# Query norms ahead of the split decays, feed-forward work begun inside the last attention iterations, last chunk in halves

**Trace summary.** The page is one execution under the profiler, slowest core; times in us unless marked ns, Lnnn a source line. Parts: engine busy times, 40 slices in busy tenths (PEclk is TensorE's granted clock), DMA queues, the critical chain, the costliest instruction groups (busy, mean ns, idle before and its releaser), DMA issues.

```text
span 1764.9 us, 40803 instructions; the slowest of 8 cores (1753.8 to 1764.9 us)
## 1 busy us (share of the span) xinstructions
PE 1651.5 (94%) x13108; PEld 950.1 (54%) x13108; DVE 1305.2 (74%) x2233; ACT 1110.5 (63%) x1589; POOL 587.2 (33%) x316
## 2 busy tenths in 40 slices
PE   2699999999999999579999999999999999999997
PEld 2477777777778777334444444444444444444443
DVE  5477678997767898577867778686777868777673
ACT  2456666666666666476766667666666766666662
POOL 4255655555565555312122221222212122221210
PEclk9799999999999999789999999999999999999999
DMA  9688666656666655633333333332333333333321
GB/s 301 197 227 232 174 176 170 163 157 174 169 174 176 167 159 161 203 96 106 128 95 115 102 122 113 102 126 93 123 102 117 116 100 117 99 125 106 105 86 62
DMA packets 175922, 248.68 MB, mean 141 GB/s; under 512 B 65888, under 2 KB 119040, under 8 KB 175584
## 3 DMA queue, kind: packets, MB, share of 16 engines
q1 hardware_dynamic: 175200, 245.73, 47.0%
q0 software_dynamic: 512, 0.35, 0.1%
HBM read 172.61 MB, written 64.88 MB: 135 GB/s over the span
## 4 chain that ended last, share of the span: by engine, by line
PE 83%; DVE 4%; issue 4%; SPq 4%; DMA 3%; ACT 2%; DVEq 0%; ACTq 0%
PE PY L777 24%; PE PH L768 24%; PE PYW L806 6%; PE PA L568 6%; PE PA L578 5%; PE PC L568 4%; PE PB L578 4%; SPq L336 3%; DMA W2Q<-Wg 1%; DMA scr_att<-GO 1%; PE PC L598 1%; PE PB L598 1%; PE PB L638 1%; PE PB L641 1%; PE PS L605 1%
## 5 line engine op out<-in xcount | busy, mean ns | idle before, releaser
L768 PE MATMUL PH<-W1Q,XNT 128*128 128x512 fp8e4 x2048 | 451.2, 381 | 13.4 <-DVE XNT L1120 12.0
L777 PE MATMUL PY<-W2Q,HQF 128*128 128x512 fp8e4 x2048 | 455.4, 381 | 5.0 <-DVE HQF L1105 5.0
L768 PEld LDWEIGHTS PH<-W1Q,XNT 128*128 128x128 bf16 x2048 | 201.2, 98 | 258.3 <-issue 19.5
L777 PEld LDWEIGHTS PY<-W2Q,HQF 128*128 128x128 bf16 x2048 | 201.1, 98 | 249.0 <-issue 9.3
L549 POOL TENSOR_TENSOR ATN<-ATBB,RR 128x1024 bf16<-128x1024 bf16 x32 | 60.8, 1901 | 558.5 <-DVE RR L1167 558.5
L1081 DVE SCALAR_TENSOR_TENSOR HG<-PH,A1ALL,B1BC 128x1024 f32<-128x1024 f32 x128 | 163.7, 1279 | 20.6 <-PE PH L768 20.0
L1423 ACT ACTIVATE HQI<-HG,QS 128x1024 int8<-128x1024 f32 x128 | 136.6, 1137 | 45.5 <-DVE QS L1176 45.5
L1088 DVE TENSOR_REDUCE HMX<-HG 128x1 f32<-128x1024 f32 x128 | 155.0, 1211 | 0.3 <-issue 0.3
L1414 ACT ACTIVATE DUMPB<-HG 128x1024 bf16<-128x1024 f32 x128 | 135.3, 1057 | 25.9 <-ACT HG L1408 24.8
L1408 ACT ACTIVATE HG<-HG 128x1024 f32<-128x1024 f32 x128 | 134.8, 1053 | 20.3 <-DVE HG L1081 19.7
L561 POOL TENSOR_TENSOR XB<-X,B2BC 128x1024 f32<-128x1024 f32 x32 | 75.3, 2354 | 214.6 <-DVE YOUT L1194 214.6
(11 more groups left out here) (186 smaller groups left out, 2697.1 us busy)
## 6 DMA issues: line engine op xcount, KB each, us to landing
X<-x SPq DMA_DIRECT2D x64, 512.0 KB, 4.9
WST<-w1t SPq DMA_DIRECT2D x64, 512.0 KB, 4.9
WST<-w2t SPq DMA_DIRECT2D x64, 512.0 KB, 4.1
scr_hq<-HQI SPq DMA_DIRECT2D x128, 128.0 KB, 1.8
HQS<-scr_hq SPq DMA_DIRECT2D x128, 128.0 KB, 3.0
y<-YOUT SPq DMA_DIRECT2D x32, 512.0 KB, 2.7
scr_g<-GO SPq DMA_DIRECT2D x32, 256.0 KB, 3.4
QZ<-QT SPq DMA_DIRECT2D x64, 128.0 KB, 6.0
```

The lines of the kernel that those rows point to most:

```text
L768: m = e.matmul(PH[pr % 2][:, ns * 512:(ns + 1) * 512], XNT[c % 2][:, kt, :], W1Q[:, lo:lo + 512], start=(kt == 0), stop=(kt == 7))
L777: m = e.matmul(PY[:, ns * 512:(ns + 1) * 512], HQF[:, kt, :], W2Q[:, kt * E + ns * 512: kt * E + (ns + 1) * 512], start=(kt == 0), stop=(k ...
```

**Old kernel.**

| what | value |
|---|---|
| median of 3 runs (lowest to highest) | 1766.64 us (1764.99 to 1767.26) |
| profiled execution: its own time | 1766.47 us |
| profiled execution: span of the slowest core (core 1) | 1764.9 us |
| spans of all 8 cores | 1753.8 to 1764.9 us |
| PE busy | 1651.5 us, 94% of the span |
| DVE busy | 1305.2 us, 74% |
| ACT busy | 1110.5 us, 63% |
| share of PE in the chain that ended last | 83% |
| PE idle before `PH<-W1Q,XNT`, whole span | 13.4 us |
| bias load `B1BC` (2048 KB): issue to landing | 10.8 us |

**Task.**

```python
xn = layernorm(x)
# attention: l_mat is the causal decay matrix exp(cum_log_i - cum_log_j)
q, k = l2norm(xn @ Wq), l2norm(xn @ Wk)          # per head
scores = einsum('bhid,bhjd->bhij', q, k) * l_mat
out = rms_norm(scores @ v) * rms_w
att = out * silu(xn @ Wg) @ Wo
# feed-forward: rows quantized to 8 bits, weights to -1, 0, 1
def bitlinear(x, w, b):
    xn = rmsnorm(x)
    return activation_quant(xn) @ weight_quant(w).T + b
ffn = bitlinear(gelu(bitlinear(xn, w1, b1)), w2, b2)
return x + att + ffn
```

**Modification.** Five things move. In the attention loop, the matmuls that sum the squares of the queries (`s_pqn`) stand ahead of the transposition of the split decays (`STG`) and no longer wait for the copy of its result (`s_lt`); the copy of the next chunk's turned rows (`rows`) stands one weight step earlier. The normalization and quantization of feed-forward chunk 0 go from iterations 32 and 33 to iterations 31 and 32 on VectorE and ScalarE, its transposition and its first product `hidden(0, 0)` into iteration 32 on TensorE, and those of chunk 1 into iteration 33, so that its turned rows come behind the second bias of chunk 0; the bias rows are loaded in iteration 32, ahead of the last two weight pieces, in place of iteration 33. In iteration 32 VectorE's last two weight steps stand behind the masking. For chunk 31 of the feed-forward loop, the scales are made ahead of the turned attention rows. The last quarter of the last chunk's product, its closing update and its store are done in two halves of 512 columns. The small tiles of the quantization (`XQS`, `XQT`, the columns in `BCOL`) are declared earlier, so they get other addresses.

```diff
--- before.py
+++ after.py
...
+        def store_x(c):
+            e.wait_ge(s_xq, c + 1)
+            e.dma_start(out=sXQ[c * C:(c + 1) * C, :], in_=XQI[:]).then_inc(d_xw, 16)
+
+        def load_xq(c):
+            e.wait_ge(d_xw, 16 * c)
+            if c >= 2:
+                e.wait_ge(s_xqt, c - 1)
+            for q in range(4):
+                e.dma_start(out=XQS8[32 * q:32 * q + 32, :].rearrange("t (g w) -> t g w", g=4),
+                            in_=blocks(sXQ, c, 256, q)).then_inc(d_xr, 16)
...
+            if c == NCH:
+                e.wait_ge(s_g, NCH)
+                e.dma_start(out=B1BC[:], in_=dB1.broadcast_to([128, FF])).then_inc(d_bias, 16)
+                e.dma_start(out=B2BC[:], in_=dB2.broadcast_to([128, E])).then_inc(d_bias, 16)
+            if c == NCH + 1:
+                store_x(1)
+                load_xq(1)
             if 1 <= c <= NCH:
                 load_w(4 * c - 2)
             if 1 <= c <= NCH:
                 load_w(4 * c - 1)
-            if c == NCH + 1:
-                e.wait_ge(s_g, NCH)
-                e.dma_start(out=B1BC[:], in_=dB1.broadcast_to([128, FF])).then_inc(d_bias, 16)
-                e.dma_start(out=B2BC[:], in_=dB2.broadcast_to([128, E])).then_inc(d_bias, 16)
...
+        for h in range(2):
+            hf = slice(512 * h, 512 * h + 512)
+            e.wait_ge(s_yout, NCH + h)
+            e.dma_start(out=dy[T - C:T, hf], in_=YOUT[(NCH - 1) % 2][:, hf]).then_inc(d_y[(NCH - 1) % 2], 16)
...
+
+
+        def hidden(c, pr):
+            n = 4 * c + pr
+            if n == 0:
+                e.wait_ge(s_xnt, NCH + 1)
+                e.wait_ge(s_wt, 32)
+            elif n == 1:
+                e.wait_ge(s_p, 2 * NCH)
+            else:
+                e.wait_ge(s_hb, n - 1)
...
+            if c == NCH:
+                e.wait_ge(s_xqb, 8)
+                e.wait_ge(s_e, 2 * a + 1)
+                turn(PAT, XN, 8, s_tx)
             if c < NCH:
                 if c == 0:
                     for p in range(2):
@@ -721,9 +754,14 @@
                 else:
                     e.wait_ge(s_e, 2 * a + 1)
                 plain(PA, WG, c, s_g, (s_xnt, c + 2) if c + 1 < NCH else None)
-                e.wait_ge(s_stg, c + 1)
+                e.wait_ge(s_qsq, c + 1)
                 e.wait_ge(s_cc, c + 1)
                 e.wait_ge(s_kn, c + 1)
+                for f in range(8):
+                    m = e.matmul(PT[:, 64 + 2 * f:66 + 2 * f], SQ[:, f * 128:(f + 1) * 128],
+                                 ONP[:], start=True, stop=True)
+                m.then_inc(s_pqn, 1)
+                e.wait_ge(s_stg, c + 1)
                 if c == 0:
                     e.wait_ge(s_rdz, 1)
                 turn(PTT, STG, 2, s_tl)
@@ -738,39 +776,23 @@
                 scores(PB, a, 0)
                 e.wait_ge(s_e, 2 * a + 2)
                 scores(PC, a, 1)
-            if c < NCH:
-                e.wait_ge(s_qsq, c + 1)
-                e.wait_ge(s_lt, c + 1)
-                for f in range(8):
-                    m = e.matmul(PT[:, 64 + 2 * f:66 + 2 * f], SQ[:, f * 128:(f + 1) * 128],
-                                 ONP[:], start=True, stop=True)
-                m.then_inc(s_pqn, 1)
+            if c == NCH:
+                hidden(0, 0)
...
+            if b == NCH - 1 and q == 3:
+                for ns in range(2):
+                    for kt in range(24, 32):
+                        m = e.matmul(PY[:, ns * 512:(ns + 1) * 512], HQF[:, kt, :],
+                                     W2Q[:, kt * E + ns * 512: kt * E + (ns + 1) * 512],
+                                     start=False, stop=(kt == 31))
+                    m.then_inc(s_py, 1)
+                return
...
+            if c < NCH:
+                for q in range(0 if c else 1, 4):
                     hidden(c, q)
...
             if c == NCH + 1:
-                top(0)
+                top(1)
...
-            if c == NCH:
+            if c == NCH - 1:
                 step(e.tensor_mul(RRA[:], MV[:, 1:2 * NCH:2], RSA[:]))
                 own()
                 e.tensor_mul(RRA[:], RRA[:], RSA[:]).then_inc(s_m2, 1)
...
             if c == NCH:
+                integers()
+            if c == NCH - 1:
                 e.wait_ge(s_r2, 1)
                 e.tensor_mul(RRA[:], RRA[:], RSA[:]).then_inc(s_rra, 1)
...
+            if 1 <= c < NCH - 1:
+                rows(c + 1)
             weights(c, 1)
             if c == 0:
                 project(2)
                 project(3)
-            if c + 1 < NCH:
-                rows(c + 1)
+                rows(1)
             if 0 <= a < NCH:
                 decayed(a, 0)
-            weights(c, 2)
-            weights(c, 3)
+            if c == NCH:
+                rows(NCH)
+            else:
+                weights(c, 2)
+                weights(c, 3)
...
+            if c == NCH:
+                weights(c, 2)
+                weights(c, 3)
...
-            if c == NCH + 1:
-                integers()
-                rows(NCH)
+            if c == NCH - 1:
+                top(0)
...
+            if b < NCH - 1:
+                e.scalar_tensor_tensor(out=YOUT[b % 2][:], in0=PY[:], scalar=A2[b % 2][:],
+                                       in1=XB[b % 2][:], op0=OP.mult, op1=OP.add).then_inc(s_yout, 1)
+                return
+            for h in range(2):
+                e.wait_ge(s_py, 4 * b + 4 + h)
+                hf = slice(512 * h, 512 * h + 512)
+                e.scalar_tensor_tensor(out=YOUT[b % 2][:, hf], in0=PY[:, hf], scalar=A2[b % 2][:],
+                                       in1=XB[b % 2][:, hf], op0=OP.mult, op1=OP.add).then_inc(s_yout, 1)
...
-            if first:
-                top(1)
             if not last:
                 largest(c, 0)
+            if first:
+                turned_x(1)
...
-            if not first:
+            if not first and c != NCH - 1:
                 turned_att(b)
             if not last:
                 scales(c)
-            if c + 1 < NCH:
+            if c == NCH - 1:
+                turned_att(b)
+            if not first and not last and c + 1 < NCH:
                 turned_x(c + 1)
             if c + 2 < NCH:
                 top(c + 2)
...
-                e.wait_ge(s_rra, 2)
-                e.wait_ge(s_g, NCH)
+                e.wait_ge(s_rra, 1)
+                e.wait_ge(s_q, NCH)
...
+            if c == NCH:
+                rounded(0)
             if c == NCH + 1:
-                centred(0)
+                centred(1)
...
             if c == NCH + 1:
-                rounded(0)
-            if c == NCH:
+                rounded(1)
+            if c == NCH - 1:
...
+            if c == NCH - 1:
+                centred(0)
...
-            if first:
-                centred(1)
             if not last:
                 gelu(c, 1)
-            if first:
-                rounded(1)
...
```

More of the change, by code:

```diff
@@ L159, in build_program @@
     XQI = sbB("XQI", [128, E], I8)
+    XQS = sbB("XQS", [128, E // 4], I32)
+    XQT = sbB("XQT", [128, E // 4], I32)
+    bcoln = ["xmx", "tx", "ru", "qx", "mxh", "ssh", "m2h", "sqm", "r2h", "t1", "rm2"]
+    BCOL = {n: sbB("b_" + n, [128, 1]) for n in bcoln}
     B1BC = sbB("B1BC", [128, FF])
@@ L165, in build_program @@
     HSS = [sbB("HSS%d" % i, [128, 4]) for i in range(2)]
-    bcoln = ["xmx", "tx", "ru", "qx", "mxh", "ssh", "m2h", "sqm", "r2h", "t1", "rm2"]
-    BCOL = {n: sbB("b_" + n, [128, 1]) for n in bcoln}
     QS2 = [sbB("QS2_%d" % i, [128, 1]) for i in range(2)]
@@ L175, in build_program @@
     HQT = sbB("HQT", [128, FF // 4], I32)
-    XQS = sbB("XQS", [128, E // 4], I32)
-    XQT = sbB("XQT", [128, E // 4], I32)
     ATS = sbB("ATS", [128, E], BF16)
@@ L336, in load_p, with blocks @@
             e.dma_start(out=slot(n), in_=dw[i * 128:(i + 1) * 128, :]).then_inc(d_stg[n % 16], 16)
+        def blocks(scratch, r, w, j):
+            return scratch[r * C:(r + 1) * C, j * w:(j + 1) * w].rearrange("(g t) w -> t g w", g=4)
+        def store_x(c):
[8 more added lines that the diff above has]
+                            in_=blocks(sXQ, c, 256, q)).then_inc(d_xr, 16)
         load_x(0)
@@ L409, in sp @@
                         in_=sWo[i * 128:(i + 1) * 128, :]).then_inc(d_wo, 16)
-        def blocks(scratch, r, w, j):
-            return scratch[r * C:(r + 1) * C, j * w:(j + 1) * w].rearrange("(g t) w -> t g w", g=4)
         def store_y(b):
@@ L431, in sp @@
                                 in_=blocks(sHQ, b, 1024, q)).then_inc(d_hr, 16)
-            if c + 1 < NCH:
-                e.wait_ge(s_xq, c + 2)
-                e.dma_start(out=sXQ[(c + 1) * C:(c + 2) * C, :], in_=XQI[:]).then_inc(d_xw, 16)
+            if 1 <= c < NCH - 1:
+                store_x(c + 1)
             if b >= 1:
@@ L438, in sp @@
                 load_xb(c + 2)
-            if c + 1 < NCH:
[L440 to L445, removed]
+            if 1 <= c < NCH - 1:
+                load_xq(c + 1)
             if b >= 0:
@@ L457, in sp @@
```

(23 more changed lines are left out.)

**Outcome.** Run time went down by 0.69%.

The changed kernel takes 0.9931 of the time before, with a 95% interval of 0.9913 to 0.9948: about 12.2 us less than the 1765.82 us measured beside it, or some 1753.6 us. The ratio rests on its undisturbed runs, of 1752.60 and 1753.49 us; two of its four runs had one die at a granted clock of about 0.81 (2038.61 and 2050.41 us), so the plain median of all four says nothing.

What follows compares the result with a forecast made beforehand. The prediction took TensorE to set the pace in all three places. It credited 7 us in attention, 11 at the hand-over and 2 at the end: 20 us off 1766.6, or 1746.5 us, range 1735 to 1757.

Steps and rivals of the forecast that it cites:

- Attention, forecast 7 us: Attention loop: waits on the turned decays' copy (11.0 us) and turned rows (3.9 us) go; 7 of 14.9 us credited.
- Hand-over, forecast 11 us: From attention to feed-forward: earlier quantization and first product let the first down-projection start sooner; 11 us credited.
- the chain that begins with the first bias step: Hand-over: bias, gelu, scales, quantization, transposition still gate the first down-projection; it starts some 9 to 13 us sooner.
- the bias load ahead of the last weight pieces only uses up the gain: Hand-over: the bias load, 10.8 us to land, uses up the gain from moving two weight steps behind the masking.
- the first product fills a hole ahead of the last attention output: Hand-over, TensorE: the first chunk's first product, about 4 us, fills a hole before the last attention output.
- the second chunk's input lands while the first chunk's products run: Hand-over: the second chunk's input, for which TensorE idled 12.00 us, lands during the first chunk's products, so products follow on.
- The rival that the chain sets the hand-over whatever the weights do: Hand-over, bias-load-behind experiment's rival: scales, quantization, transposition and row loading set it; within 1 us of changed kernel; no chance given.
- End, forecast 2 us: Kernel end: last wait of 5.00 us shortens by about 1.2 us, halved closing update hides 0.8 us; together 2.
- The strongest way to a slower end: Last two iterations: VectorE and ScalarE delayed about 15 us, norm wait returns whole at the masking; then about 1771 us.

**Why the time fell by 12 us and not by 20.**

The forecast was 1746.5 us, within 1735 to 1757 us, as 7 us from attention, 11 us from the hand-over and 2 us from the end. It came out at 0.9931 of before (0.9913 to 0.9948), about 1753.6 us: the direction held, the range held with 3 us to spare, and of the 20 us some 8 were missing, about 7 of them in the hand-over. By hand-over is meant the stretch from the copy of the last chunk's gate to the first matmul with the second feed-forward weights (the down-projection). The main cause is that 2.5 MB of bias rows were put ahead of the last two weight pieces in the DMA queue: with these rows put behind the pieces and nothing else changed, the hand-over took 63.1 us in place of 67.4 us in the mean over the cores.

The kernel is faster because TensorE, which sets the pace, waits less in three places while its work is unchanged (1651.5 us busy before and after). With only the query norms and the turned rows moved, the kernel took 0.9972 of before, 4.9 us less. With only the hand-over moved, it took 0.9978, 3.9 us less. The closing part shows in the stretch from the first down-projection to the end, 976.5 us after 978.7 us in the mean over the cores, 2.2 us; against the two runs that left this part as it was (978.1 and 978.4 us) it is 1.6 to 1.9 us. No run timed it by itself.

*Attention, forecast 7 us.* The step was that the wait on the copy of the turned decays (11.0 us in 500 us) and the one on the turned rows (3.9 us) go, and that part comes back at the masking, because VectorE is heavily loaded. The mechanism was right, and the measured 4.9 us, with an interval of 2.5 to 7.4 us, cannot be told from the 7. The first wait vanished and the second halved, and 4.2 us came back on the query norms' reader, which stands right behind the masking on VectorE, and 2.2 us on the gate's copy on ScalarE.

*Hand-over, forecast 11 us.* This term failed in size: it brought 3.9 us by itself (2.1 to 5.7 us), and in the mean over the cores the stretch went from 71.4 to 67.4 us. The forecast let the chain that begins with the first bias step start 9 to 13 us sooner. Counted from the last gate copy it started 6.1 us sooner (27.7 us after 33.8 us); with the bias load behind the weight pieces it started 11.1 us sooner (22.7 us). So the bias load took 5 of these 11 us, and the chain, which grew by 2.1 us, took 2 more; 4 were left. Three statements stood behind the term.

- That the bias load ahead of the last weight pieces only uses up the gain from moving two weight steps behind the masking. It cost far more. ScalarE's wait for the weight piece grew from 1.1 to 6.9 us in the mean of the cores, and the stretch from the last gate copy to the last attention output from 22.3 to 28.0 us. With the bias load put behind the weight pieces and nothing else changed, that stretch was 23.1 us and the kernel took 0.9909 of before, 3.9 us less than the whole change; with the load at its place but cut from 2.5 to 1.0 MB, the stretch was 22.2 us and the ratio 0.9914. That is the main reason why the hand-over brought 4 us and not 11. The forecast had the price in the profile, a landing time of 10.8 us, but set it off against two weight steps on VectorE. ScalarE, whose program goes through that weight piece, has no such slack: behind it stand the second exponential, the second scores, the masking, the last output, and the centring of chunk 1's rows.
- That the first product fills a hole ahead of the last attention output. The hole was there (5.60 us of TensorE's waiting), but in front of the second scores, and the product stands behind them. With the product moved ahead of those scores, the last output came 3.4 us earlier, but the kernel took 0.9928 of before, which cannot be told from the whole change: on VectorE the first bias step stood behind the masking, and that behind the late weight piece.
- That the second chunk's input lands while the first chunk's products run, so that the products of both follow each other. That held for two of chunk 1's four: five products ran on end from 734.03 to 751.50 us. Then TensorE waited 13.05 us, where it had waited 12.02 us before. The third product of chunk 1 waits for chunk 1's first bias step, which reads its PSUM buffer out. That step writes into `HG`, and its quarter of `HG` is free once the first quantization of chunk 0 has ended, at about 756.6 us; it ran at 763.20 us, since on VectorE it stands behind the largest value of chunk 2's rows, which waited 5.49 us for ScalarE's centring behind all four quantizations. What an earlier bias step would bring, no run shows. The forecast also had the chain of bias, gelu, scales, quantization and transposition gate the first down-projection. The change started the chain earlier, but from the first bias step to the first down-projection it grew from 37.6 to 39.7 us (why was not taken apart), and its last step is not what gated: the quantized rows were ready at 766.99 us, and TensorE came to them at 772.85 us, behind the last two products of chunk 1.

The rival that the chain sets the hand-over whatever the weights do does not hold: with the bias load behind the weight pieces the hand-over took 63.1 us, and with the load cut 62.3 us, beside 67.4 us in the whole change. The times went the same way, by 3.9 and 3.0 us, though their intervals overlap with that of the whole change.

*End, forecast 2 us.* Right in mechanism and size: the wait for the last chunk's rows fell from 5.00 to 3.76 us, since the scales come ahead of a transposition of 1.25 us, and the last update from 1.28 to 0.75 us.

The strongest way to a slower end had been that the early steps and the bias load delay the last two iterations by about 15 us. The delay came, at a third of that size: 5.7 us on the last attention output. The other half of it, that the removed norm wait returns whole at the masking, did not come: 11.0 us of waiting became 4.2 us.

The Trainium skill, "DMA: Bandwidth & Descriptors", section "Queues, rings and completion order", says that each DMA engine takes a queue's descriptors in ring order. The trace agrees: on the slowest core the weight pieces that had landed within 5.7 us of their issue took up to 14.3 us behind the bias rows.

The Trainium skill, "DMA: Bandwidth & Descriptors", section "Issuing engines are not separate DMA queues", says that transfers begun by different engines still run on the same 16 DMA engines; whether issuing the bias load elsewhere would have helped, no run here shows.

**What to carry to other kernels.**

A large load moved ahead "because its buffer is free" should be priced by what stands behind it in its queue and behind that on an in-order engine, not by its own consumer: here 2.5 MB ahead of a 512 KB piece cost some 4 of the 8 us that the hand-over could bring. Work moved into a hole must stand, in that engine's program, in front of the wait that makes the hole, and it shortens the time only if the next step does not wait for something else: here the output came 3.4 us earlier and the time stayed. And when the cause of a bubble is removed, look for the step that the engine waits for next, and for what stands ahead of that step on its own engine: here a bias step ran 6.6 us after its buffer was free, since it stood behind work for the next chunk.

**What was not expected of the hardware.**

The eight cores run one program on equal amounts of data, yet in one execution they reach the last gate copy between 704.0 and 712.1 us, and in the run with only the norms and rows moved between 696.7 and 710.8 us. The metric is the slowest of them, so it moves by several microseconds for reasons that no edit here explains; the sizes above rest on means over the cores as well as on the times. What makes the cores differ was not looked into.

TensorE's granted clock was 0.66 of full speed in the mean from 710.65 to 734.03 us: it was at 0.50 (1.2 GHz) from 722 to 729 us, in and behind the wait of 5.60 us, and at 1.00 (2.4 GHz) from 730 us on, while the early product ran. The 16 matmuls of that product took 4.52 us across this rise, against 3.62 us for 16 matmuls of the same shape at the end of the kernel. In the kernel before the mean in the same stretch was 0.60, so the change did not bring the low clock.
